# A graph transformer layer: earlier search and z tiles, six GNN chunks staged through DRAM, and all FFN block gathers behind the GNN loop

## The diff under test

- `project`: all 49 z tiles come before the sort's first turn; the GNN's search (samples, blocks, base, places) stands earlier in VectorE's order; all 49 K and V tiles are made there, and ScalarE's queue issues the V stores that SyncE's did. Some input loads move to GpSimd's queue.
- Six chunks (8, 14, 21, 28, 36, 44) are gathered before the loop, in halves of 7 columns, into a new two-half buffer `staged`, and stored from it to DRAM (`staged_rows`): four chunks in `project`, ahead of chunks 0 and 1, and two in `keys`, ahead of chunks 2 and 3. In the loop SyncE loads each of them into its slot with one plain DMA.
- All 50 block gathers of the FFN's search stand behind the loop's last gather; its base and places are worked out in `carry`.

```diff
-KV_EARLY = 39
+KV_EARLY = 49
-BLOCKS_IN_KEYS, BLOCKS_IN_LOOP, BLOCKS_IN_CARRY = 8, 36, 48
+STAGED = (8, 14, 21, 28, 36, 44)
+STAGED_WITH_SORT = 4
...
+            def pool_half(pool, j):
+                s = j % 2
+                if j >= 2:
+                    pool.wait_ge(rows_out[s], 16 * (j // 2))
+                for t in range(HALF):
+                    column = STAGED[j // 2] * GNN.chunk + s * HALF + t
+                    pool.indirect_dma_start(
+                        out=rows[:, s, t, :], out_offset=None, in_=self.row_dram["gnn"][:, :],
+                        in_offset=bass.IndirectOffsetOnAxis(ap=self.edge_src["gnn"][:, column:column + 1], axis=0)).then_inc(rows_in[s], 16)
+            def sp_half(sp, j):
+                s = j % 2
+                sp.wait_ge(rows_in[s], 16 * HALF * (j // 2 + 1))
+                sp.dma_start(self.staged_dram[j, :, :], rows[:, s, :, :].rearrange("p t r -> p (t r)")).then_inc(rows_out[s], 16)
...  project, plan() of PE and ACT
-                yield from some(12, 0)
-                yield "samples", 0
-                yield from some(28, 0)
-                columns = ((0, 0), (1, 0), (1, 0), (0, 2), (0, 2), (0, 3), (0, 3))
-                rows = ((5, 0), (2, 0), (0, 5), (0, 5), (0, 5), (0, 5), (0, 9))
+                for z in range(NT):
+                    yield "z", z
+                yield "places", 0
+                columns = (0, 1, 2, 2, 2, 2, 3)
+                rows = (5, 5, 5, 5, 5, 5, 7)
...  project, GpSimd
+                for j in range(2 * STAGED_WITH_SORT):
+                    staging.pool_half(pool, j)
                 pool.wait_ge(xt_out, 16 * LOADS)
...  project, VectorE
+                stats(1)
                 find.dve_first(dve, later)
-                stats(1)
-                sort_on(4)
+                find.dve_rise(dve)
                 norm(1)
-                find.dve_rise(dve)
-                for g in range(2, LOADS):
+                stats(2)
+                find.dve_blocks(dve, banks, found_few)
+                sort_on(3)
+                norm(2)
+                for g in range(3, LOADS):
                     stats(g)
-                    sort_on(3)
+                    sort_on(5)
                     norm(g)
-                sort_on(1)
-                find.dve_blocks(dve, banks, found_few)
-                sort_on(9)
+                sort_on(15)
+                find.dve_base(dve, found_few)
+                sort_on(2)
+                find.dve_places(dve, following)
...  keys
+                for j in range(2 * STAGED_WITH_SORT, 2 * len(STAGED)):
+                    staging.pool_half(pool, j)
                 for c in range(GATHERED_EARLY, GNN.slots):
                     kv.pool_done(pool, min(((c + 1) * GNN.chunk * GNN.row - 1) // D, NT - 1))
                     self.first_gathers(pool, parts, c)
-                find.pool_blocks(pool, few, range(0, BLOCKS_IN_KEYS))
...
-                for t in range(kv_done, NT):
-                    kv.sp_v(sp, t)
-                for g in range(loads):
+                for g in range(SLOTS):
                     load_v(g)
+                halves = iter(range(2 * STAGED_WITH_SORT, 2 * len(STAGED)))
+                for j in (next(halves), next(halves), next(halves)):
+                    staging.sp_half(sp, j)
+                for g in range(SLOTS, loads):
+                    load_v(g)
+                    for j in halves:
+                        staging.sp_half(sp, j)
+                        break
...  the GNN loop
+            def sp_staged(sp, c, u):
+                n = STAGED.index(c)
+                sp.wait_ge(weighed, c - (SLOTS - 1))
+                sp.wait_ge(last_weighed, c - (SLOTS - 1))
+                sp.dma_start(got[:, u, :, :].rearrange("p (a t) r -> p a (t r)", a=2),
+                             self.staged_dram[2 * n:2 * n + 2, :, :].rearrange("a p f -> p a f")).then_inc(staged_back, 16)
...
-                    if not (isinstance(c, int) and c < GNN.slots):
+                    if c >= GNN.slots and c not in STAGED:
                         edge.pool_gather(pool, c, b, u)
-                find.pool_blocks(pool, self.search_few(FFN), range(BLOCKS_IN_KEYS, BLOCKS_IN_LOOP))
+                find.pool_blocks(pool, self.search_few(FFN), range(NS))
...  carry, and the block over the nodes
-                if find is not None:
-                    find.pool_blocks(pool, self.search_few(FFN), range(BLOCKS_IN_LOOP, BLOCKS_IN_CARRY))
+                if find is not None:
+                    find.dve_base(dve, self.search_few(FFN))
...
-                    if u == 0 and q == 2:
-                        find.pool_blocks(pool, few, range(BLOCKS_IN_CARRY, NS))
...
-                    if q == 3:
-                        find.dve_base(dve, few)
-                    elif q == 4:
-                        find.dve_places(dve, following)
```

More of the change, by code:

```diff
@@ L105, in landed @@
 def landed(g, c):
-    return 16 * sum(g.chunk - picked(g, k) for k in range(c % g.slots, c + 1, g.slots))
+    return 16 * sum(0 if g is GNN and k in STAGED else g.chunk - picked(g, k) for k in range(c % g.slots, c + 1, g.slots))
 def at(a, n):
@@ L188, in setup @@
         self.xt_dram = self.dram("xt", [NT, P, 2 * P])
+        self.staged_dram = self.dram("staged_rows", [2 * len(STAGED), P, GNN.chunk // 2 * GNN.row])
         self.v_dram = self.dram("v_rows", [NPAD, V_ROW])
@@ L421, in act_kv, with act_store, staging_parts @@
                 act.activation(K[0:rows, t, :], made[0:rows, t % 2, 0:D], ACT.Copy).then_inc(kv_taken, 1)
-            def sp_v(sp, t):
-                sp.wait_ge(kv_taken, t + 1)
-                sp.dma_start(self.v_dram[t * P:(t + 1) * P, :], v_row[:, t % VS, :]).then_inc(v_out[t % VS], 16)
+                if t > 0:
+                    Steps.act_store(act, t - 1)
+                if t == NT - 1:
+                    Steps.act_store(act, t)
+            def act_store(act, t):
+                act.wait_ge(kv_taken, t + 1)
+                act.dma_start(self.v_dram[t * P:(t + 1) * P, :], v_row[:, t % VS, :]).then_inc(v_out[t % VS], 16)
+        return Steps
+    def staging_parts(self, stack):
+        HALF = GNN.chunk // 2
+        rows = self.sb(stack, "staged", [P, 2, HALF, GNN.row])
+        rows_in = [self.sem(stack, f"staged_in{s}") for s in range(2)]
+        rows_out = [self.sem(stack, f"staged_out{s}") for s in range(2)]
+        class Steps:
+            def pool_half(pool, j):
[11 more added lines that the diff above has]
+                sp.dma_start(self.staged_dram[j, :, :], rows[:, s, :, :].rearrange("p t r -> p (t r)")).then_inc(rows_out[s], 16)
             def sp_end(sp):
-                for s in range(VS):
-                    sp.wait_ge(v_out[s], 16 * ((NT + VS - 1 - s) // VS))
+                for s in range(2):
+                    sp.wait_ge(rows_out[s], 16 * len(STAGED))
         return Steps
@@ L610, in sort_parts, with project @@
         return Steps
-    def project(self, kv, kv_done, parts, later):
+    def project(self, kv, kv_done, parts, later, staging):
         nc, io = self.nc, self.io
@@ L659, in plan @@
             def plan():
[L661 to L670, removed]
-                yield from some(12, 0)
-                yield "samples", 0
-                yield from some(28, 0)
-                columns = ((0, 0), (1, 0), (1, 0), (0, 2), (0, 2), (0, 3), (0, 3))
-                rows = ((5, 0), (2, 0), (0, 5), (0, 5), (0, 5), (0, 5), (0, 9))
-                for n in range(PART_BITS):
[L677 to L683, removed]
+                k = 0
+                for z in range(NT):
[3 more added lines that the diff above has]
+                rows = (5, 5, 5, 5, 5, 5, 7)
+                for n in range(PART_BITS):
+                    for turn, tiles in ((2 * n, columns[n]), (2 * n + 1, rows[n])):
+                        yield "turn", turn
+                        for _ in range(tiles):
+                            yield "kv", k
+                            k += 1
+                assert k == kv_done
             @block.sync
@@ L718, in clear @@
                         sp.dma_start(empty[:, g.row:g.state], minus[0:1, :]).then_inc(seg_clear, 16)
[L719 to L735, removed]
-                        kv.sp_v(sp, t)
+                for t in range(NT):
+                    sp.wait_ge(z_evac, t + 1)
+                    sp.dma_start(self.row_dram["gnn"][t * P:(t + 1) * P, :], z_row[:, t % ZS, 0:GNN.row]).then_inc(z_out[t % ZS], 16)
+                    if t % 7 == 6:
+                        a = t - 6
+                        sp.dma_start(self.xt_dram[a:a + 7, :, :].rearrange("t p f -> p t f"),
+                                     xt[:, a:a + 7, :, :].rearrange("p t k n -> p t (k n)")).then_inc(xt_out, 16)
+                    if 14 <= t < 26:
+                        clear(t - 14)
+                for j in range(2 * STAGED_WITH_SORT):
+                    staging.sp_half(sp, j)
                 sort.sp_tables(sp)
-                sp.wait_ge(src_in, 32)
```

(87 more changed lines are left out.)

15 lines of the change are left out of this document (4 added, 11 removed).

## The computation

```python
def _L0_gnn_ref(h, src, dst, W, att):              # per head: softmax over the edges of a destination
    z = jnp.einsum('ni,hoi->hno', h, W)
    e = leaky(e_src[:, src] + e_dst[:, dst])
    m = jax.ops.segment_max(e_h, dst, num_segments=N)
    ex = jnp.exp(e_h - m[dst])
    den = jax.ops.segment_sum(ex, dst, num_segments=N)
    return jax.ops.segment_sum((ex / den[dst])[:, None] * z_h[src], dst, num_segments=N)
def _L0_mix_ref(x, Wqkv, Wout, gamma):
    q = jax.nn.softmax(q, axis=-1) * SCALE
    k = jax.nn.softmax(k, axis=2)
    context = jnp.einsum('bhnd,bhne->bhde', k, v)
    out = jnp.einsum('bhde,bhnd->bhne', context, q)
    ...
def _L0_ffn_ref(x, ...):                           # graph attention -> scores -> top 2 of 4 experts
    ...
xn = _layernorm(x)
x = x + _L0_gnn_ref(xn, src, dst, ...) + _L0_mix_ref(xn[None], ...)[0]
x = x + _L0_ffn_ref(_layernorm(x)[None], ...)[0]
```

## The kernel as it stood

| what | value |
|---|---|
| median of 3 executions | 2869.3 us (2868.26 to 2869.63) |
| span of the profiled execution | 2864.7 us |
| VectorE (DVE) busy | 2087.9 us, 73% |
| GpSimd (POOL) busy | 1944.8 us, 68% |
| TensorE (PE) busy | 1522.4 us, 53% |
| ScalarE (ACT) busy | 1298.1 us, 45% |
| gathers of `edges_got` in the loop | 728 |
| gathers of `edges_got` before the loop | 56 |

### One profiled run, no edit

One profiled execution on the slowest core, in us unless ns is written; L12 is line 12 of the kernel. 1 busy time (PEld: TensorE's weight loads), 2 busy tenths in 40 slices (PEclk: granted clock), 3 DMA queues, 4 the chain that ended last, 5 costly groups with the idle time before them and its releaser, 6 DMA issues. The chain is left out here.

```text
span 2864.7 us, 22765 instructions
## 1 busy us (share of the span) xinstructions
PE 1522.4 (53%) x5476; PEld 945.2 (33%) x5476; DVE 2087.9 (73%) x3315; ACT 1298.1 (45%) x3172; POOL 1944.8 (68%) x1978
## 2 busy tenths in 40 slices
PE   2647740223222222222153299999999999984323
PEld 1433330111111111111043056555555555551023
DVE  6978889899888888889394556555565555567657
ACT  1533238899888888887242033222222222220022
POOL 0456467777777777777667677777777777777560
PEclk9868875555555555555555599999999999997666
DMA  4522546777667767775661422222222222222195
GB/s 140 181 76 70 148 123 234 232 234 251 227 227 227 229 227 235 234 233 194 195 177 43 113 48 52 50 50 50 50 55 61 52 52 50 50 57 40 22 317 225
DMA packets 222469, 396.02 MB, mean 138 GB/s; under 512 B 50867, under 2 KB 174370, under 8 KB 214912
## 3 DMA queue, kind: packets, MB, share of 16 engines
q1 hardware_dynamic: 137604, 263.49, 26.0%
q0 software_dynamic: 75632, 122.58, 19.1%
q10 hardware_dynamic: 9100, 8.50, 0.9%
HBM read 204.85 MB, written 189.59 MB: 138 GB/s over the span
## 5 line engine op out<-in xcount | busy, mean ns | idle before, releaser
L1235 POOL DMA_INDIRECT stage_got<-ffn_rows,setup_src_ffn x860 | 841.0, 978 | 261.8 <-issue 261.8
L1235 POOL DMA_INDIRECT edges_got<-gnn_rows,edges_src_gnn x728 | 690.0, 948 | 240.5 <-issue 216.9
L1346 DVE TENSOR_TENSOR_SCAN stage_y<-stage_decays,stage_y 128x960 f32<-128x960 f32 (+2 forms) x256 | 520.8, 2089 | 5.0 <-issue 4.9
L2173 PE MATMUL stage_ph<-ffn_xt_all,stage_w 128*128 128x448 f32 x896 | 384.3, 570 | 98.8 <-ACT stage_hid L2234 58.5
L1362 ACT ACTIVATE stage_rows<-stage_y 128x3640 f32<-128x3640 f32 (+1 forms) x88 | 399.9, 4544 | 0.0
L1635 PE MATMUL stage_pm<-setup_ident,stage_mix_parts 128*128 128x128 f32 x98 | 33.4, 445 | 502.2 <-DVE stage_mix_parts L1708 401.1
L2295 DVE TENSOR_TENSOR stage_start_parts<-stage_pk,stage_of_tile 128x490 f32<-128x490 f32 x328 | 209.2, 667 | 116.2 <-PE stage_pk L2165 111.3
L2165 PE MATMUL stage_pk<-stage_start_parts 128*128 128x490 bf16 x984 | 243.5, 385 | 64.1 <-DVE stage_start_parts L2295 48.6
L1322 DVE TENSOR_TENSOR stage_y<-edges_got,stage_weights 128x896 f32<-128x896 f32 x168 | 262.6, 1667 | 0.3 <-ACT stage_weights L1301 0.3
L2173 PEld LDWEIGHTS stage_ph<-ffn_xt_all,stage_w 128*128 128x128 f32 x896 | 175.4, 199 | 241.4 <-issue 142.8
L2298 DVE TENSOR_REDUCE stage_got<-stage_start_parts 128x20 f32<-128x980 f32 x164 | 192.6, 1174 | 15.3 <-issue 0.4
(11 more groups left out here) (482 smaller groups left out, 3025.6 us busy)
## 6 DMA issues: line engine op xcount, KB each, us to landing
state_gnn<-stage_rows SPq DMA_DIRECT2D x56, 1848.0 KB, 7.4
y<-search_found SPq DMA_DIRECT2D x28, 896.0 KB, 4.2
tail_fin_y<-y SPq DMA_DIRECT2D x7, 3584.0 KB, 17.0
stage_got<-ffn_rows,setup_src_ffn POOLq DMA_INDIRECT x860
edges_got<-gnn_rows,edges_src_gnn POOLq DMA_INDIRECT x784, 3.3
state_ffn<-stage_rows SPq DMA_DIRECT2D x32, 384.0 KB, 2.4
mix_rows<-stage_mix_parts SPq DMA_DIRECT2D x49, 131.0 KB, 2.5
x_again_mix<-mix_rows SPq DMA_DIRECT2D x7, 917.0 KB, 6.2
```

Of the source, the lines that this page charges most:

```text
L1235: pool.indirect_dma_start(out=got[:, u, t, :], out_offset=None, in_=self.row_dram[g.name][:, :], in_offset=bass.IndirectOffsetOnAxis(ap=sr ...
L1346: ins = dve.tensor_tensor_scan(some, r[s][:, 0:b - a, :].rearrange("p c t -> p (c t)"), some, 0.0, ALU.mult, ALU.add)
L2173: mm = pe.matmul(ph[:, f % 2 * 2 + half, 0:HALF], w1[:, e, k, f * P:(f + 1) * P], xt_all[:, k, at(b * (B * P) + half * HALF, HALF)], start ...
```

## Expected

It took GpSimd's gathers to bound the GNN loop, then VectorE and ScalarE. Its terms, -62 + 28 - 5 + 3 + 4 = -32 us, gave 2837 us; the range was 2805 to 2868 us.

## On the chip

The edit saved 1.3% of the run time.

The kernel took 2832.14 us (median, 2831.12 to 2833.35) against 2868.94 us before: a ratio of 0.9872, 95% interval 0.9858 to 0.9886, or 36.8 us less. The profiled executions have spans of 2829.3 and 2864.7 us, so the two traces hold 35.4 us of it.

What follows compares the result with a forecast made beforehand.

Steps and rivals of the forecast that it cites:

- GpSimd's gathers are the limit of the loop, at 17.4 us a chunk, and VectorE needs about 16: GNN loop: GpSimd takes 17.4 us for a chunk of 14 gathers; VectorE, waiting 1.48 us a chunk, could take about 16.
- The limit then passes to VectorE and ScalarE, and the rest of the relief is lost: GNN loop: 104 us taken off GpSimd exceeds VectorE's waits of about 72 us, so VectorE and ScalarE become the limit.
- The loop gains 62 us: GNN loop: of VectorE's waits of about 72 us, 62 us are gained.
- a discount of 10 us: GNN loop: part of VectorE's 72 us of waits not counted as gain, as waits between VectorE and ScalarE come back.
- The 22 more block gathers behind the loop cost 28 us: Loop's end: 50 block gathers instead of 28 follow the last gather; most of the 22 extra, 28 us, are exposed.
- GpSimd has lost its lead by the loop's end, as no chunk after 44 is staged: Loop's end: with no staged chunk after 44 GpSimd loses its lead again, so the extra block gathers are mostly exposed.
- Base and places leave the block over the nodes, 5 us gained, and cost carry 3 us: Block over the nodes and `carry`: moving base and places gains about 5 us in the first, costs some 3 in the second.
- The blocks before the loop lose 4 us in all: `project` and `keys`: project's last gather comes some 10 us later, keys gives about as much back, V loads wait; 4 us lost.

## Afterwards

### Why the prediction was right, and where its terms were off

The forecast was 2837 us, 32 us gained; measured were 2832.1 us, 36.8 us gained. The main cause of the gain is that six of the 52 chunks that GpSimd gathered inside the GNN loop are gathered ahead of it and stored to DRAM (the staged chunks) and reach their slots in the loop by a plain DMA: the loop falls from 953.9 to 883.6 us, 70.3 us, and without the staged chunks but with everything else changed it takes 953.0 us and the kernel is 0.39% slower than before, not 1.28% faster.

- *GpSimd's gathers are the limit of the loop, at 17.4 us a chunk, and VectorE needs about 16.* Right, and shown. The chunk's rhythm was 17.5 us and is 15.6 us now. VectorE's waits for gathers in the loop, 64.4 us, are gone.
- *The limit then passes to VectorE and ScalarE, and the rest of the relief is lost.* Right for VectorE, which is now busy 847.6 of the loop's 883.6 us. 84 gathers are 104 us of GpSimd's time, the loop gained 70 us. With eight staged chunks the loop takes 884.2 us, no less, and GpSimd only waits longer for slots (52.8 against 25.9 us from 600 to 1300 us). ScalarE is busy 808.6 us; that it limits the loop as well is not shown.
- *The loop gains 62 us.* The term was undersized by 8 us. It took 72 us of VectorE's waits and then a discount of 10 us, for waits between VectorE and ScalarE that would come back; none came back.
- *The 22 more block gathers behind the loop cost 28 us.* The mechanism is right, the size 21 us: VectorE's wait at the barrier rose from 11.0 to 32.1 us. With the FFN's block gathers, base and places put back where they had been, and all else as changed, it was 7.0 us and the kernel 0.43% faster, about 12 us. The move of the block gathers, net, is a loss.
- *GpSimd has lost its lead by the loop's end, as no chunk after 44 is staged.* Only partly. GpSimd's last gather ended 42.7 us before VectorE's last instruction of the loop (1279.85 against 1322.5 us), where it was 33.9 us before the change; this longer lead is why the block gathers cost 21 us and not 28. More lead was lost elsewhere: early staged chunks filled it to its bound of four slots, and GpSimd then stood waiting for slots. With chunks 12, 20, 28, 36, 45 and 54 staged in place of 8, 14, 21, 28, 36 and 44, the lead is 61.5 us, the wait at the barrier 13.5 us and the kernel 0.78% faster than the changed one. Whether the later first chunk or the later last one does more was not tested.
- *Base and places leave the block over the nodes, 5 us gained, and cost carry 3 us.* The block over the nodes gained 10.4 us and `carry` lost nothing (-0.6 us).
- *The blocks before the loop lose 4 us in all: `project` gets some 10 us longer, and `keys` gives about as much back but for the V loads' wait.* This is the term that failed: they lost 25.5 us. `project`'s part was near: GpSimd's last gather there ended 7.0 us later and the block took 6.6 us more. But `keys` was to get about 6 us shorter and got 18.9 us longer, and two steps were wrong there. That the V loads stand in SyncE's queue behind the stores of staged halves was named but given next to no price: it made VectorE wait 23.5 us for the FFN's sample matmuls, 2.9 us before the change, and without the staged chunks 2.9 us again, so that the block took 81.4 us and not 102.0. With the stores in ScalarE's queue the wait was 6.8 us, but VectorE then waited 10.9 us for GpSimd at the block's end, and the block took 96.3 us. And the K and V tiles that left `keys` were to give about 10 us back: without staging that block still took 81.4 us against 83.1. VectorE sets its length, busy 73.3 us before the change and 72.6 us with the tiles gone and nothing staged, as it takes the maximum over all 49 K tiles either way.

So the mechanism of the gain was right, but that the total is near to within 5 us is in part luck: the loop, its barrier and the nodes together came out 20.6 us better than forecast, `carry` 3.6 us, and the blocks before the loop 21.5 us worse. In all, staging cost 31 us before the loop, as the same kernel without it began the loop at 407.9 instead of 438.9 us; the new order of `project` had won 5.5 us.

Each part alone, by ratios to the kernel before: the new order of `project` gives 0.28%; staging on top of it (with the FFN's block gathers moved) 1.67%, which is 48 us; moving the block gathers costs 0.67% without staging and 0.43% with it. A kernel with seven of the twelve staged halves in `project`, chunk 3 gathered at the loop's head, the stores of `keys` on ScalarE's queue, and the later staged chunks took 2800.6 us, 0.9737 of the kernel before (0.9720 to 0.9753), against 0.9872 for the change as it stands.

What stays open: the wait that is left in that best kernel at the loop's barrier, 14.6 us with the 50 block gathers behind the loop, was not tried with part of those gathers elsewhere. Nor was it shown whether ScalarE would hold the loop if VectorE had less to do.

### What to carry to other kernels

When one engine's queue paces a loop, its work is only worth moving up to the next engine's own rate, and that rate can be read beforehand: the period of a step less the wait for the pacing engine. Work moved ahead of the loop is not free there, because each block's barrier waits for the engine that it was moved on; count that engine's work between every two barriers, and keep its stores out of a queue whose later entries others wait for. Where a few steps are relieved, spread them so that the first is not too early and the last is near the end, so that a lead limited by its buffer slots is never full: a full lead is idle time that the work behind the loop would have used.

### What the runs showed of the hardware

GpSimd's indirect gathers have no fixed price. In the loop one takes 948 ns, in `keys` those into the staging buffer took 1362 ns on average. GpSimd's and VectorE's timelines of the changed kernel, in `keys` (start, duration, idle before), show when:

```profile
369.46 1.63 POOL L450 DMA_INDIRECT rows_staged<-gnn_rows,edges_src_gnn  x1 [0.30 <-issue]
...
377.21 6.95 POOL L450 DMA_INDIRECT rows_staged<-gnn_rows,edges_src_gnn  x1 [0.30 <-issue]
384.46 0.95 POOL L450 DMA_INDIRECT rows_staged<-gnn_rows,edges_src_gnn  x1 [0.30 <-issue]
```

```profile
337.74 21.08 DVE L1172 TENSOR_REDUCE keys_kmax_parts<-rows_X 128x256 f32<-128x12544 f32 x1
...
362.44 13.63 DVE L1190 TENSOR_TENSOR rows_X<-rows_X,keys_kmax_parts 128x1792 f32<-128x1792 f32 x7
...
376.51 6.83 DVE L281 TENSOR_TENSOR edges_later_nodes<-setup_lane,search_search_ffn 128x6400 bf16<-128x6400 f32 x1
```

While VectorE subtracts two tensors that both lie in SBUF (seven instructions of 1.95 us), a gather takes 1.63 us, and the one that meets the single instruction of 6.83 us takes 6.95 us, to just after its end. Beside VectorE's maximum of 21.08 us, which has one input, gathers take 0.94 to 0.95 us, and beside the loop's weighting and scans, whose second input lies in PSUM, they keep their 948 ns. The Trainium skill, page "SBUF — State Buffer", section "SBUF: two separate sides", says that VectorE and GpSimd share a port pair as an exclusive lock, and that an instruction of VectorE with two SBUF inputs takes it against a GpSimd operation that reads SBUF; the two durations agree with that. That this lock is the cause was not tested by a run of its own. The 28 staging gathers of `keys` took 38.1 us of GpSimd's time, where 948 ns each would be 26.5 us; as the fourth V load stands behind the store of the last half, this is likely part of the 23.5 us.

A block's barrier had a price of its own. GpSimd, where it was the last to arrive, was idle 8.0 us at the end of `project` and 9.6 us at the end of the loop before its next instruction; at the end of `keys`, in the kernel with chunk 3 gathered at the loop's head and three staged chunks in `project`, it was 6.5 us.
